# Counts ahead of the last output products, these products between the gathers, and an early SiLU

## The chip, the cores and the metric

The program runs on the 8 cores of one Trainium2 chip, one launch, no traffic between the cores. The metric is the device time of the slowest core, in microseconds (us). Engines: PE = TensorE, DVE = VectorE, ACT = ScalarE, POOL = GpSimd, SP = SyncE.

## The reference, cut to what matters

The input is x, 8 batches of 1024 tokens of 256 features, in float32. With `xn = layernorm(x)` the result is `x + attention(xn) + ffn(xn)`.

```python
# attention: per feature a decayed running sum over the tokens, then RMS norm, then o_w
S = lam * S + k * v_t;  o_t = q * S
o = o * rsqrt(mean(o * o) + EPS) * norm_weight
attention = o @ o_w.T
# ffn: a shared expert for every token ...
shared = silu(xf @ sw1.T) * (xf @ sw3.T) @ sw2.T
# ... and 2 of 8 routed experts, chosen by softmax scores, a bias and groups
counts = bincount(topk_idx)
routed_in = xf[flat_idx] * weights
routed_out = grouped(silu(grouped(routed_in, w1, counts)) * grouped(routed_in, w3, counts), w2, counts)
out = shared.at[flat_idx].add(routed_out)
```

`flat_idx` holds expert numbers from 0 to 7, and it is used as a row index. So `routed_in` has 16384 rows, but each is one of the rows 0 to 7 of `xf` times a weight, and all of the routed result is added to the rows 0 to 7. The `counts` of the experts cut the 16384 rows, in order, into 8 groups, one for each expert's weights.

## The kernel before, in words

Each core computes its own batch (1024 tokens) of the layer norm, the attention and the shared expert. Besides, all cores route all 8192 tokens, since the groups depend on the counts of all of them, and core c then adds up what goes to row c. Its last output is that one row (`row_y`).

Each engine runs its own list of instructions in order, and semaphores connect them. Nothing plans this at run time: the order in the text of each engine's block is the order of the work. The stages at the end of the kernel are these.

- **Up products and logits** (up to some 43 us): PE makes the gate and up products of the shared expert (L842) and the routing logits (L854); ACT squares and applies Silu; DVE scans the attention state.
- **Output products** (`o_part` and `d_part`, both through `out_products`, matmul on L899). The 8 tiles of 128 own tokens are cut into 4 parts of 2 tiles. `o_part(i)` multiplies the attention state by `wo` into PSUM bank 2, `d_part(i)` the shared expert's hidden values by `wdn` into bank 3. Each has one bank, so the next part waits until the one before is drained. A part is 8 instructions in the trace. ACT drains the parts 0 to 2 (`drain_o`, L408, and `drain_d`, L413); DVE adds part 3 straight from PSUM.
- **The row's own path**: ACT, PE and POOL make the row's own shared-expert and attention result (L986 to L1006, L1014 to L1036). `row_en` on POOL (L325) is the last input of the row products (`quarters`, L1024).
- **Ranks and counts.** DVE ranks the experts of each token, in two batches. ACT gives the softmax's exponentials for them (`router_exp`, L366). The result is `picked` (L672) and, a little later, each token's weight (L689 to L695). PE sums `picked` over all tokens with four bf16 matmuls (L1039) into `p_count`. DVE turns this into the group ends (L798, L800).
- **Weights, transposes, gathers, reduces.** The 64 blocks of 128 tokens are taken in 4 quarters. For a quarter q, `weights(q)` on DVE writes `ws` (L779 to L790), `weight_transposes(q)` on PE transposes it (four transposes, L1050, into bank 0), and the transposes are copied out to `ws_t[q]`: quarter 0 by ACT (L446), the others by DVE (`copy_weights`, L795). `gather(n)`, n from 0 to 7, two for each quarter, multiplies `ws_t` with the row's expert products (L1064); ACT applies Silu to the result (L451); `reduce(n)` on PE sums it up, weighted with `ws` (L1075, 16 instructions). A gather from n = 2 on waits until Silu n - 2 has read its PSUM buffer.
- **The end.** After `copy_weights(3)` DVE adds the output products to x for all 8 tiles (`add_parts`, `add_o`, `add_d`, L493 to L511), then copies the sum of the reduces (L819), and after three more short steps on PE and DVE the row is done (L824) and stored.

ACT's function tables: an automatic load (ACT_TABLE_LOAD) stands ahead of an activation whose function isn't in the table that is loaded. Copies appear under either table without a load of their own.

The order of PE's list around the change, before: `o_part(2)`, the transposition of `a_parts` (L1020), the row products (L1024), `d_part(2)`, `o_part(3)`, the counts (L1039), the first half of `d_part(3)`, `weight_transposes(0)`, the second half of `d_part(3)`, `gather(0)`, `gather(1)`, `weight_transposes(1)`, and then the loop over n: `gather(n + 2)`, in n = 0 and 2 a block of transposes, `reduce(n)`. ACT's list, before: Silu of the row (L399), a copy (L400), `router_exp(1)`, `drain_o(0)`, copies for the row (L419, L420), `drain_d(0)`, `drain_o(1)` and so on. `o_part(1)` on PE waits for both tiles of `drain_o(0)`. SP's and POOL's lists aren't touched, and no DMA moves.

Of the kernel before, what the change touches and what calls it, by code (L numbers as in the profile page):

```python
# [4 lines left out]
P = 128  # L5
# [9 lines left out]
NCH = TOKENS // CHUNK  # L15
CT = CHUNK // P
# [14 lines left out]
NB = len(BATCHES)  # L31
# [4 lines left out]
OT = NT * TT // OWN_PARTS  # L36
# [11 lines left out]
def build(nc, x_t, x_own, x_row, small, w_up, w_down, w_o, w1, w2, w3, identity, consts, out_own, out_row):  # L48
    f32, f32r, bf16, i32 = mybir.dt.float32, mybir.dt.float32r, mybir.dt.bfloat16, mybir.dt.int32
    ALU = mybir.AluOpType  # L50
    ACT = mybir.ActivationFunctionType
    AX = mybir.AxisListType
    V, G, A, T = nc.vector, nc.gpsimd, nc.scalar, nc.tensor
# [8 lines left out]
    with ctx:  # L62
        def sb(name, shape, dt=f32):
            return ctx.enter_context(nc.sbuf_tensor(name, shape, dt))

        def sem(name):
            return ctx.enter_context(nc.semaphore(name))
# [19 lines left out]
        e_sb = sb("e_sb", [P, KC, SEQ])  # L87
# [7 lines left out]
        wo = sb("wo", [P, KC, DIM])  # L95
# [18 lines left out]
        ones_b = sb("ones_b", [P, P], bf16)  # L114
# [8 lines left out]
        var_eps = sb("var_eps", [P, NT * TT])  # L123
        neg_mean = sb("neg_mean", [P, NT * TT])
        power = sb("power", [P, 1])
        rstd = sb("rstd", [P, NT * TT])
        shift = sb("shift", [P, NT * TT])

# [37 lines left out]
        picked = sb("picked", [P, NTT, E], bf16)  # L166
# [28 lines left out]
        o_bank, d_bank = bank[2], bank[3]  # L195
# [6 lines left out]
        p_count = bank[0][:, 0:P]  # L202
# [15 lines left out]
        rstd_step, power_set = sem("rstd_step"), sem("power_set")  # L218
# [6 lines left out]
        o_ready, o_drained, d_ready, d_drained = sem("o_ready"), sem("o_drained"), sem("d_ready"), sem("d_drained")  # L225
# [13 lines left out]
        scaled, picked_ready, row_ready = sem("scaled"), sem("picked_ready"), sem("row_ready")  # L239
        count_ready, count_sb, ends_sb = sem("count_ready"), sem("count_sb"), sem("ends_sb")  # L240
# [89 lines left out]
        def _(act):  # L330
# [32 lines left out]
            def router_exp(b):  # L363
                act.wait_ge(scaled, b + 1)
                at = slice(CT * BATCHES[b][0], CT * BATCHES[b][1])
                A.activation(prob[:, at, :], prob[:, at, :], ACT.Exp).then_inc(exp_ready, 1)  # L366
# [32 lines left out]
            A.activation(row_act[:, :], p_s[0:2 * SLOT, :], ACT.Silu).then_inc(row_silu, 1)  # L399
            A.activation(row_up[:, :], p_s[2 * SLOT:4 * SLOT, :], ACT.Copy).then_inc(row_silu, 1)  # L400
            router_exp(1)

            def drain_o(i):
                act.wait_ge(o_ready, i + 1)
                for t in range(OT):
                    n = OT * i + t
                    at = (TT * (n % 2)) + n // 2
                    A.activation(o_part_sb[:, n, :], o_bank[:, t * DIM:(t + 1) * DIM], ACT.Copy, scale=rms[:, at:at + 1])\  # L408
                        .then_inc(o_drained, 1)
# [417 lines left out]
        def _(pe):  # L827
# [67 lines left out]
            def out_products(bank_of, rows_of, w, tiles):  # L895

                for t in tiles:
                    for k in range(KC):
                        last = T.matmul(bank_of[:, t * DIM:(t + 1) * DIM], rows_of(t, k), w[:, k, :],  # L899
                                        start=(k == 0), stop=(k == KC - 1))  # L900
                return last

            def o_part(i):
                if i:
                    pe.wait_ge(o_drained, OT * i)
                out_products(o_bank, lambda t, k: e_sb[:, k, (OT * i + t) * P:(OT * i + t + 1) * P], wo, range(OT))\
                    .then_inc(o_ready, 1)

            def d_part(i, tiles=range(OT)):
                pe.wait_ge(h_ready, 2 * (i // 2) + 2)  # L910
                if i:
                    pe.wait_ge(d_drained, i)
                at = OT * (i % 2)
                last = out_products(d_bank, lambda t, k: gated[:, i // 2, k, (at + t) * P:(at + t + 1) * P], wdn, tiles)
                if OT - 1 in tiles:
                    last.then_inc(d_ready, 1)
# [9 lines left out]
            for k in range(KC):  # L926
                last = T.matmul(p_wg, avg[:, :], wg[:, k, :], start=(k == 0), stop=(k == KC - 1))
# [24 lines left out]
            for k in range(KC):  # L952
                last = T.transpose(p_row[:, k * E:k * E + E], row_n[:, k * P:(k + 1) * P], ident[0:E, 0:E])
# [30 lines left out]
            for k in range(KC):  # L984
                for c in range(4):
                    last = T.matmul(p_s[SLOT * c:SLOT * c + SLOT, :], row_x[:, k, :], wup[:, k, c * P:(c + 1) * P],  # L986
                                    start=(k == 0), stop=(k == KC - 1))
            last.then_inc(s_ready, 1)
            pe.wait_ge(o_scaled, KC)
            o_part(0)  # L990
            pe.wait_ge(row_sq_ready, 1)
            pe.wait_ge(row_prod, 1)
# [3 lines left out]
            pe.wait_ge(down_in, 16)  # L996
            d_part(0)
            o_part(1)

            pe.wait_ge(row_ht_ready, 2)  # L1000
            pe.wait_ge(w1_in, 32)
            pe.wait_ge(w3_in, 32)
            for k in range(KC):
                for c in range(4):
                    w = (w1_sb, w3_sb)[c // 2]
                    last = T.matmul(p_ab[SLOT * c:SLOT * c + SLOT, :], row_x[:, k, :],  # L1006
                                    w[:, k, 4 * (c % 2):4 * (c % 2) + 4, :].rearrange("p g h -> p (g h)"),
                                    start=(k == 0), stop=(k == KC - 1))
# [4 lines left out]
            for g in range(4):  # L1013
                last = T.transpose(p_ab_t[:, g * P:(g + 1) * P], ab_sb[:, g * P:(g + 1) * P], ident)  # L1014
            last.then_inc(ab_tr, 1)
            o_part(2)
            pe.wait_ge(zeros_set, 9)
            pe.wait_ge(a_step, 6)
            pe.wait_ge(h_ready, 4)
# [2 lines left out]
            def quarters(w, weights, start, stop):  # L1022
                for c in range(4):
                    last = T.matmul(p_y[SLOT * c:SLOT * c + w.shape[1], :], w, weights[:, c * QTR:(c + 1) * QTR],  # L1024
                                    start=start, stop=stop)
                return last
# [5 lines left out]
            for k in range(KC):  # L1032
                last = quarters(row_en[:, k, :], wo[:, k, :], False, k == KC - 1)
            last.then_inc(row_shared, 1)
            d_part(2)
            o_part(3)  # L1036
            pe.wait_ge(picked_ready, NB)
            for q in range(NCH):
                last = T.matmul(p_count, ones_b[:, :], picked[:, CT * q:CT * q + CT, :].rearrange("p t e -> p (t e)"),  # L1039
                                start=(q == 0), stop=(q == NCH - 1))  # L1040
            last.then_inc(count_ready, 1)
            d_part(3, [0])

            def weight_transposes(q):
                pe.wait_ge(ws_ready, 2 * q + 2)
                if q:
                    pe.wait_ge(ws_sb, q)
                for j in range(4):
                    t = CT * q + 4 * j
                    last = T.transpose(p_wst[:, j * P:(j + 1) * P],  # L1050
                                       ws[:, t:t + 4, :].rearrange("p t r -> p (t r)"), ident)
                last.then_inc(ws_tr, 1)

            def gather(n):

                q = n // 2
                pe.wait_ge(ws_sb, q + 1)
                if n == 0:
                    pe.wait_ge(a_ready, 4)
                if n >= 2:  # L1060
                    pe.wait_ge(row_act_ready, n - 1)
                for j in range(2):
                    at = (2 * n + j) % 4
                    last = T.matmul(z[n % 2][:, j * TILE:(j + 1) * TILE], ws_t[q][:, at * P:(at + 1) * P],  # L1064
                                    a_blk[:, :, :].rearrange("p t h -> p (t h)"), start=True, stop=True)
                last.then_inc(gathered, 1)

            def reduce(n):

                pe.wait_ge(row_act_ready, n + 1)  # L1070
                if n == 0:
                    pe.wait_ge(row_added, 1)
                for j in range(8):
                    c = j % 4
                    last = T.matmul(p_acc[SLOT * c:SLOT * c + SLOT, :], ws[:, 8 * n + j, :],  # L1075
                                    s_rows[:, n % ROW_BUFS, j * HID:(j + 1) * HID],
                                    start=(n == 0 and j < 4), stop=(n == NTT // 8 - 1 and j >= 4))
                last.then_inc(reduced, 1)

            weight_transposes(0)  # L1080
            d_part(3, [1])
            gather(0)
            gather(1)
            weight_transposes(1)
            for n in range(NTT // 8):
                if n + 2 < NTT // 8:
                    gather(n + 2)
                if n in (0, 2):
                    weight_transposes(n // 2 + 2)
                reduce(n)  # L1090
# [8 lines left out]
            for g in range(E):  # L1099
                last = quarters(h_row[:, g:g + 1], w2_sb[:, g, :], g == 0, g == E - 1)  # L1100
# [85 lines left out]
```

## Time and profile before

| | |
|---|---|
| median of 3 runs | 85.11 us |
| the runs | 84.68, 85.11, 86.1 us |
| the profiled execution | 84.5 us |
| its span, slowest core (core 7) | 82.7 us |
| spans of the cores | 81.5 to 82.7 us |
| granted TensorE clock, share of full | 1.0 on seven cores, 0.998 on core 1 |
| busy: PE, DVE, ACT, POOL | 89%, 70%, 56%, 12% of the span |

The span runs from the first to the last instruction of the slowest core; the time of an execution also has what lies around it. All rows are of core 7. In a timeline a row has the start, the time taken, the engine, the line, the operation and the tiles, and how many instructions were merged (x8); in square brackets stands how long the engine was idle before it and who ended that. Matmuls overlap, and their ends are modelled: the step from one group's start to the next one's start says more than the duration. PEld is PE's weight load.

### The profile page before, as it was taken

To read this page: it belongs to the slowest core of one execution; us is meant where nothing else is said; L and a number is where in the kernel's file an instruction comes from. 1 tells how busy PE (TensorE), PEld (TensorE's weight loads), DVE (VectorE), ACT (ScalarE), POOL (GpSimd) and SP (SyncE) were. 2 spreads that over 40 slices of the span, in tenths; PEclk is the share of its full clock that TensorE was granted. 3 is DMA by queue.
4 is the path that set the end of the run, shared out by engine and by line. 5 is a ranking of instruction groups with operands and counts; after the bars stand their busy time and mean duration, and the time that the engine had idled before them with its cause. 6 is when DMAs were issued, how large, how long until landed. Compare 5 with 4: busy or idle time off the path is not lost.

```text
span 82.7 us, 1890 instructions; the slowest of 8 cores (81.5 to 82.7 us)
## 1 busy us (share of the span) xinstructions
PE 73.9 (89%) x742; PEld 47.7 (58%) x742; DVE 58.0 (70%) x197; ACT 46.4 (56%) x65; POOL 9.8 (12%) x30
## 2 busy tenths in 40 slices
PE   3999499999979999999999999996995949999880
PEld 3998376553634544535538882784883716656560
DVE  2078993299993689999998999995029286599710
ACT  0335552999923999960856924267200993858000
POOL 6005763000000006100002000024000000000000
PEclk9999999999999999999999999999999999999999
DMA  0899999999999998799998000000000000003730
GB/s 17 213 213 271 340 301 277 333 353 366 359 315 317 349 307 320 183 256 234 285 291 309 8 0 0 0 0 0 8 0 4 0 0 0 0 0 109 279 135 1
DMA packets 4681, 13.96 MB, mean 169 GB/s; under 512 B 568, under 2 KB 832, under 8 KB 4544
## 3 DMA queue, kind: packets, MB, share of 16 engines
q1 hardware_dynamic: 4216, 13.63, 53.2%
q10 hardware_dynamic: 456, 0.21, 1.0%
q8 instruction: 6, 0.10, 0.5%
q14 instruction: 3, 0.02, 0.1%
HBM read 12.79 MB, written 1.05 MB: 167 GB/s over the span
## 4 chain that ended last, share of the span: by engine, by line
PE 59%; DVE 22%; DMA 6%; issue 3%; ACT 3%; POOL 2%; POOLq 0%; SPq 0%; DVEq 0%
PE pair L842 16%; PE pair L899 15%; PE pair L854 10%; DMA own<-x_own 6%; DVE e_sb L483 6%; DVE xt L516 3%; PE pair L1064 3%; PE pair L1050 3%; DVE own L496 2%; PE pair L1006 2%; DVE own L493 2%; PE pair L1024 2%; PE pair L833 2%; PE pair L921 1%; PE pair L1075 1%
## 5 line engine op out<-in xcount | busy, mean ns | idle before, releaser
L842 PE MATMUL pair<-xnt,wup 128*128 128x512 f32 x32 | 16.0, 611 | 0.0
L921 PE MATMUL pair<-ones 128*128 128x128 f32 x54 | 9.0, 327 | 1.3 <-DVE ones_b L700 1.3
L451 ACT ACTIVATE xt<-pair 128x1024 f32<-128x1024 f32 x8 | 8.1, 1025 | 2.6 <-PE pair L1064 2.6
L921 PEld LDWEIGHTS pair<-ones 128*128 128x128 f32 x54 | 8.2, 236 | 1.5 <-DVE ones_b L700 1.3
L842 PEld LDWEIGHTS pair<-xnt,wup 128*128 128x128 f32 x32 | 5.3, 189 | 5.0 <-issue 4.9
L899 PE MATMUL pair<-wdn,xn 128*128 128x256 f32 x32 | 8.1, 391 | 0.0
L899 PE MATMUL pair<-wo,e_sb 128*128 128x256 f32 x32 | 7.7, 382 | 0.0
L350 ACT ACTIVATE sq_b<-xt 128x2048 f32<-128x2048 f32 x4 | 7.4, 1902 | 0.0
L854 PE MATMUL pair<-xt,wgx 128*32 128x256 f32 x112 | 7.4, 382 | 0.0
L899 PEld LDWEIGHTS pair<-wdn,xn 128*128 128x128 f32 x32 | 5.7, 190 | 1.6 <-issue 0.8
L899 PEld LDWEIGHTS pair<-wo,e_sb 128*128 128x128 f32 x32 | 5.9, 190 | 0.9 <-issue 0.2
L1064 PE MATMUL pair<-a_blk,ws_tr_sb 128*128 128x512 f32 x16 | 5.6, 440 | 0.8 <-DVE ws_tr_sb L795 0.8
L350 ACT ACTIVATE sq<-xt 128x2048 f32<-128x2048 f32 x3 | 5.6, 1906 | 0.0
L854 PEld LDWEIGHTS pair<-xt,wgx 128*32 128x32 f32 x112 | 3.3, 109 | 3.4 <-issue 1.5
L1075 PE MATMUL pair<-xt,ws 128*32 128x128 f32 x128 | 4.9, 278 | 0.1
L795 DVE CAST ws_tr_sb<-pair 128x512 fp32r<-128x512 f32 x3 | 2.1, 691 | 3.5 <-PE pair L1050 3.5
L361 ACT ACTIVATE l_sb<-pair 128x512 f32<-128x512 f32 x2 | 1.2, 598 | 5.9 <-PE pair L854 5.9
L1075 PEld LDWEIGHTS pair<-xt,ws 128*32 128x32 f32 x128 | 3.1, 109 | 2.2 <-ACT xt L451 1.1
L854 PE MATMUL pair<-sq_b,wsq 128*32 128x256 f32 x64 | 4.2, 380 | 0.0
L413 ACT ACTIVATE xt<-pair 128x512 f32<-128x512 f32 x3 | 1.8, 598 | 3.7 <-PE pair L899 3.7
L373 ACT ACTIVATE xn<-own,shift,rstd 128x256 f32<-128x256 f32 x4 | 2.2, 595 | 3.0 <-POOL shift L302 3.0
L1050 PE MATMUL pair<-ident,ws 128*128 128x128 f32 x16 | 2.5, 279 | 1.4 <-DVE ws L790 1.4
(178 smaller groups left out, 128.5 us busy)
## 6 DMA issues: line engine op xcount, KB each, us to landing
xt<-x_t SPq DMA_DIRECT2D x7, 1024.0 KB, 17.4
xt<-w SPq DMA_DIRECT2D x4, 512.0 KB, 7.0
own<-x_own SPq DMA_DIRECT2D x4, 256.0 KB, 5.5
sq<-w SPq DMA_DIRECT2D x1, 1024.0 KB, 11.4
out_own<-own SPq DMA_DIRECT2D x4, 256.0 KB
wup<-w_up SPq DMA_DIRECT2D x1, 512.0 KB, 7.7
wdn<-w_down SPq DMA_DIRECT2D x1, 256.0 KB, 20.8
wo<-w_o SPq DMA_DIRECT2D x1, 256.0 KB, 17.7
```

The lines of the kernel that those rows point to most:

```text
L350: A.activation(sq_of[a][:, :, h * HALF:h * HALF + HALF], xt[:, :, HALF * j:HALF * j + HALF], ACT.Square).then_inc(sq_ready, 1)
L373: A.activation(xn[:, t, :], own[:, t, :], ACT.Identity, bias=shift[:, t:t + 1], scale=rstd[:, t:t + 1]).then_inc(xn_ready[i], 1)
L451: A.activation(s_rows[:, n % ROW_BUFS, :], z[n % 2][:, :], ACT.Silu).then_inc(row_act_ready, 1)
L483: V.tensor_tensor_scan(e_sb[:, k, TILE * i:TILE * i + TILE], lam[:, k:k + 1].to_broadcast([P, TILE]), xnt[:, i, k, :], start, ALU.mult, AL ...
L516: V.scalar_tensor_tensor(e_sq[:, k, :], e_sb[:, k, :], c_sq[:, k:k + 1], e_sb[:, k, :], ALU.mult, ALU.mult).then_inc(esq_ready, 1)
L842: last = T.matmul(up[i][2 * m + n], wup[:, k, cols], xnt[:, i, k, :], start=(k == 0), stop=(k == KC - 1))
L854: last = T.matmul(to[:, halves, :], w[:, SLOT * slot:SLOT * slot + SLOT], groups[:, c, halves, :], start=(start and j == 0), stop=(stop an ...
L899: last = T.matmul(bank_of[:, t * DIM:(t + 1) * DIM], rows_of(t, k), w[:, k, :], start=(k == 0), stop=(k == KC - 1))
L921: T.matmul(bank[6][:, 0:P], ones[:, :], ones[:, :], start=True, stop=True)
L1050: last = T.transpose(p_wst[:, j * P:(j + 1) * P], ws[:, t:t + 4, :].rearrange("p t r -> p (t r)"), ident)
L1064: last = T.matmul(z[n % 2][:, j * TILE:(j + 1) * TILE], ws_t[q][:, at * P:(at + 1) * P], a_blk[:, :, :].rearrange("p t h -> p (t h)"), sta ...
L1075: last = T.matmul(p_acc[SLOT * c:SLOT * c + SLOT, :], ws[:, 8 * n + j, :], s_rows[:, n % ROW_BUFS, j * HID:(j + 1) * HID], start=(n == 0 a ...
```

## The change

The four count matmuls move from behind `o_part(3)` to behind `o_part(2)`. `o_part` can now be given a single tile. The halves of `o_part(3)` and `d_part(3)` move: one half of o behind `weight_transposes(0)`, the other behind `gather(1)`, one half of d behind `weight_transposes(1)`, the other behind `gather(2)`. And ACT applies Silu to one column (`power`, into `silu_first`, which nothing reads) behind `router_exp(1)`, which puts the load of Silu's table there.

```diff
--- before.py
+++ after.py
@@ -123,6 +123,7 @@
         var_eps = sb("var_eps", [P, NT * TT])
         neg_mean = sb("neg_mean", [P, NT * TT])
         power = sb("power", [P, 1])
+        silu_first = sb("silu_first", [P, 1])
         rstd = sb("rstd", [P, NT * TT])
         shift = sb("shift", [P, NT * TT])
 
@@ -399,6 +400,8 @@
             A.activation(row_act[:, :], p_s[0:2 * SLOT, :], ACT.Silu).then_inc(row_silu, 1)
             A.activation(row_up[:, :], p_s[2 * SLOT:4 * SLOT, :], ACT.Copy).then_inc(row_silu, 1)
             router_exp(1)
+            act.wait_ge(power_set, 1)
+            A.activation(silu_first[:, :], power[:, :], ACT.Silu)
 
             def drain_o(i):
                 act.wait_ge(o_ready, i + 1)
@@ -900,11 +903,12 @@
                                         start=(k == 0), stop=(k == KC - 1))
                 return last
 
-            def o_part(i):
+            def o_part(i, tiles=range(OT)):
                 if i:
                     pe.wait_ge(o_drained, OT * i)
-                out_products(o_bank, lambda t, k: e_sb[:, k, (OT * i + t) * P:(OT * i + t + 1) * P], wo, range(OT))\
-                    .then_inc(o_ready, 1)
+                last = out_products(o_bank, lambda t, k: e_sb[:, k, (OT * i + t) * P:(OT * i + t + 1) * P], wo, tiles)
+                if OT - 1 in tiles:
+                    last.then_inc(o_ready, 1)
 
             def d_part(i, tiles=range(OT)):
                 pe.wait_ge(h_ready, 2 * (i // 2) + 2)
@@ -1014,6 +1018,11 @@
                 last = T.transpose(p_ab_t[:, g * P:(g + 1) * P], ab_sb[:, g * P:(g + 1) * P], ident)
             last.then_inc(ab_tr, 1)
             o_part(2)
+            pe.wait_ge(picked_ready, NB)
+            for q in range(NCH):
+                last = T.matmul(p_count, ones_b[:, :], picked[:, CT * q:CT * q + CT, :].rearrange("p t e -> p (t e)"),
+                                start=(q == 0), stop=(q == NCH - 1))
+            last.then_inc(count_ready, 1)
             pe.wait_ge(zeros_set, 9)
             pe.wait_ge(a_step, 6)
             pe.wait_ge(h_ready, 4)
@@ -1033,13 +1042,6 @@
                 last = quarters(row_en[:, k, :], wo[:, k, :], False, k == KC - 1)
             last.then_inc(row_shared, 1)
             d_part(2)
-            o_part(3)
-            pe.wait_ge(picked_ready, NB)
-            for q in range(NCH):
-                last = T.matmul(p_count, ones_b[:, :], picked[:, CT * q:CT * q + CT, :].rearrange("p t e -> p (t e)"),
-                                start=(q == 0), stop=(q == NCH - 1))
-            last.then_inc(count_ready, 1)
-            d_part(3, [0])
 
             def weight_transposes(q):
                 pe.wait_ge(ws_ready, 2 * q + 2)
@@ -1078,13 +1080,17 @@
                 last.then_inc(reduced, 1)
 
             weight_transposes(0)
-            d_part(3, [1])
+            o_part(3, [0])
             gather(0)
             gather(1)
+            o_part(3, [1])
             weight_transposes(1)
+            d_part(3, [0])
             for n in range(NTT // 8):
                 if n + 2 < NTT // 8:
                     gather(n + 2)
+                if n == 0:
+                    d_part(3, [1])
                 if n in (0, 2):
                     weight_transposes(n // 2 + 2)
                 reduce(n)
```

## Rows read from the trace of the kernel before

**Rows 1.** Chain of waits, in order of time: start, us, what.
```profile
71.91 0.69 DVE ws_tr_sb L795
...
78.04 0.21 DVE acc_sb L819
```
**Rows 2.** Waits from 50 us on: engine, line, releaser, us in total, times, longest.
```profile
PE pair L1050 <- DVE ws L790: 1.4, 2, 1.0
...
PE pair L1064 <- DVE ws_tr_sb L795: 0.8, 1, 0.8
PE pair L1024 <- POOL row_en L325: 0.6, 1, 0.6
```
**Rows 3.** Timeline of PE from 50 us to the end.
```profile
56.02 0.27 PE L1020 MATMUL pair<-ident,a_parts 128*128 128x128 f32 x1
...
57.50 1.99 PE L899 MATMUL pair<-wdn,xn 128*128 128x256 f32 x8
...
61.06 0.39 PE L1039 MATMUL pair<-picked,ones_b 128*128 128x128 bf16 x4
...
64.70 1.20 PE L1064 MATMUL pair<-a_blk,ws_tr_sb 128*128 128x512 f32 x4
65.74 0.60 PE L1050 MATMUL pair<-ident,ws 128*128 128x128 f32 x4
67.13 0.72 PE L1064 MATMUL pair<-a_blk,ws_tr_sb 128*128 128x512 f32 x2 [0.79 <-DVE ws_tr_sb L795]
...
69.47 0.72 PE L1064 MATMUL pair<-a_blk,ws_tr_sb 128*128 128x512 f32 x2
70.12 0.65 PE L1075 MATMUL pair<-xt,ws 128*32 128x128 f32 x16
70.69 0.74 PE L1064 MATMUL pair<-a_blk,ws_tr_sb 128*128 128x512 f32 x2
71.27 0.60 PE L1050 MATMUL pair<-ident,ws 128*128 128x128 f32 x4
71.80 0.64 PE L1075 MATMUL pair<-xt,ws 128*32 128x128 f32 x16
```
**Rows 4.** Timeline of DVE from 36 us on.
```profile
54.84 0.42 DVE L672 TENSOR_TENSOR picked<-rank,cst 128x256 bf16<-128x256 bf16 x1
...
56.87 0.19 DVE L695 TENSOR_TENSOR row_wl<-row_w,row_wh 128x32 f32<-128x32 f32 x1
61.48 0.29 DVE L798 TENSOR_REDUCE count<-pair 128x8 f32<-128x128 f32 x1 [4.42 <-PE pair L1039]
...
63.01 0.28 DVE L790 TENSOR_TENSOR ws<-hot,row_wl 128x128 f32<-128x128 f32 x1
...
66.37 0.69 DVE L795 CAST ws_tr_sb<-pair 128x512 fp32r<-128x512 f32 x1 [1.75 <-PE pair L1050]
```
**Rows 5.** Timeline of ACT from 36 us on.
```profile
44.48 0.28 ACT L400 ACTIVATE row_up<-pair 64x128 f32<-64x128 f32 x1
44.78 1.28 ACT L366 ACT_TABLE_LOAD   x1
46.09 0.45 ACT L366 ACTIVATE prob<-prob 128x288 f32<-128x288 f32 x1
46.56 0.84 ACT L408 ACTIVATE xt<-pair,rms 128x256 f32<-128x256 f32 x2
...
47.40 0.18 ACT L420 ACTIVATE row_rms<-pair 128x1 f32<-128x1 f32 x1
...
64.66 1.28 ACT L451 ACT_TABLE_LOAD   x1
65.96 2.95 ACT L451 ACTIVATE xt<-pair 128x1024 f32<-128x1024 f32 x3
```
**Rows 6.** Timeline of PE from 43.5 to 50.5 us.
```profile
46.51 1.99 PE L899 MATMUL pair<-wdn,xn 128*128 128x256 f32 x8
48.34 1.89 PE L899 MATMUL pair<-wo,e_sb 128*128 128x256 f32 x8
```

## The prediction

> **What bounds the kernel now.** I read the chain of waits first, from its end. Behind the copy of the accumulator at 78.04 us there is only the short path to the last row sum, which the change doesn't touch. The last stretch ahead of it is DVE's run from the copy of the fourth weight block (71.91) to that copy: 6.13 us of adds back to back, nothing late in between [rows 1]. So whatever starts that copy sets the end. It starts when PE has issued `weight_transposes(3)`, 71.27 to 71.87 [rows 3]. Everything that PE does before this point counts, microsecond for microsecond; what it does after it has 0.6 us of room, because the reduces end before DVE is free.
>
> Second, the waits from 50 us on. PE stands idle for three reasons only: 1.4 us in two waits for DVE's weights (`ws`), 0.8 for DVE's copy of the transposed weights, 0.6 for POOL's `row_en` [rows 2]. Third, the timeline of DVE shows why the first of these exists: DVE had `picked` at 55.26 and its last preparation at 57.06, and then idled 4.42 us until the counts came from PE at 61.48, because `d_part(2)` and `o_part(3)` stood ahead of them in PE's order; from the counts to the first weights it takes 61.48 to 63.29 [rows 4].
>
> Fourth, ACT. The gathers' Silu needs its table, and that load stands at 64.66 to 65.94, in front of the first Silu [rows 5]. But the gather that would need that Silu's result, at 67.13, was ended by DVE's copy, not by ACT [rows 2, 3]: the load costs nothing where it is.
>
> **The change part by part.** I follow PE from the start of `d_part(2)` (57.50) to the start of `weight_transposes(3)` (71.27): 13.77 us before [rows 3].
>
> *Counts ahead.* Four small matmuls now issue behind `o_part(2)`, ahead of the transposition of `a_parts` at 56.02 [rows 3]. Right behind it PE idles 0.6 us for POOL [rows 2], so the count, 0.39 for its four in the old place [rows 3], lies under that idle: cost 0, and 0.39 if that cover were gone. They add a wait for `picked_ready` in PE's order, behind which stand the transposition, the row products and `d_part(2)`; `picked` is there at 55.26 and PE comes at 56.02 or later, so it is met. DVE gets its counts when it is free, at 57.1 or so, and has `ws` 1.81 later (63.29 minus 61.48), near 58.9, and the second block's weights at most another 1.81 later. Both of the PE's waits for `ws` are gone, and DVE then idles instead, which costs nothing.
>
> *The products in between.* Nothing is added: the 8 instructions of `o_part(3)` and the 8 of `d_part(3)` are cut into halves and set where PE had waited for a copy. Steps from start to start: a part of 8 takes 1.83 (46.51 to 48.34) [rows 6], so a half 0.92; a block of transposes 0.53 (71.27 to 71.80); the first two gathers 1.04 (64.70 to 65.74); later a gather 0.65 ahead of a reduce (69.47 to 70.12), 0.58 ahead of transposes (70.69 to 71.27); a reduce 0.57 (70.12 to 70.69) [rows 3]. In the new order: `d_part(2)` 1.83, transposes 0.53, half o 0.92, two gathers 1.04, half o 0.92, transposes 0.53, half d 0.92, gather(2) 0.65, half d 0.92, transposes 0.53, reduce(0) 0.57, gather(3) 0.65, reduce(1) 0.57, gather(4) 0.58: 11.16 us against 13.77. Gain 2.61, if no wait comes back.
>
> What is late next? A gather needs the copied transposes. By DVE that took 1.39 from the start of the transposes to the gather (65.74 to 67.13) [rows 3]; the new cover is transposes and a half part, 0.53 + 0.92 = 1.45. It holds, by 0.06. The same cover stands for the first block, which ACT copies behind its `drain_d(2)`. The third and fourth blocks' weights need DVE's copy of the block before (0.69) and at most the 1.81 above, 2.50 [rows 4]; between `weight_transposes(1)` and `(2)` PE now has 3.55 us of work, between `(2)` and `(3)` 2.90: covered. The Silus, 0.98 each (2.95 for 3) [rows 5], are paced by the gathers.
>
> *Silu's table early.* Here I see a price. The load and a Silu of one column go into ACT's order behind the second Exp, which ends at 46.54. What stood there is `drain_o(0)`, 46.56 to 47.40 [rows 5], and PE's `o_part(1)`, which starts at 48.34 [rows 6], waits for it. Now: load 46.56 to 47.84, the one-column Silu (no such row: between nothing and the 0.28 of a 64x128 copy; nearest the one-column copy, 0.18) to 48.05, drain 48.07 to 48.91 [rows 5]. `o_part(1)` starts at 48.95 instead of 48.34, and a part that starts after a wait has its first weight load bare, 1.99 instead of 1.89 [rows 6]: 0.61 + 0.10 = 0.71 later. PE is on the path from there on, and the one idle stretch behind it (0.6, for POOL) hangs on ACT and POOL work that itself waits for PE, so it moves along. At 64.66 the load saves nothing, as shown, and in the new order it would have had o, transposes and d (2.37) behind the gathers to hide 1.28 plus one Silu.
>
> How long a table load holds ACT is the place to weigh a rule. In the row, the load starts 0.02 behind the activation before it (44.76 to 44.78) and the Exp starts 0.03 behind its end (46.06 to 46.09) [rows 5]: 1.28 in all. The Trainium skill ("ScalarE: Activation LUTs", What ACT_TABLE_LOAD costs) charges a switch of tables 2.66 us, because it counts a drain of 1.38 as well; by that the delay would be 2.09, and the gain 0.52. The trace shows no such drain around the load at 44.78, so I take the row.
>
> **Sum.** 2.61 minus 0.71 is 1.90 us. The profiled execution took 84.5 (span 82.7 and 1.8 around it), so 82.6 by its measure. The three runs shown lie 0.2, 0.6 and 1.6 above it; with 0.3 for that, 82.9.
>
> **The rivals.**
> - *The early load is free* (B): something I don't see lets `o_part(1)` start on time, or the load isn't done where the line stands. Then 2.61 whole: 84.5 - 2.61 + 0.3 = 82.2. Against it: ACT's rows stand back to back there and PE's wait is explicit.
> - *The load holds ACT twice as long* (C): a drain, or a second load for the copies behind it, costs another 1.28. Delay 1.99, gain 0.62: 84.2. Against it: the plain copy after a Silu, at 44.48, stands without a load of its own, and the load at 44.78 has no gap around it [rows 5].
> - *The waits come back* (D): the two covers of 1.45 against 1.39 fail, since ACT's copy queues behind another drain, or DVE's comes late. Say each gather waits 0.4 and shows its bare weight load of 0.10: 1.0 lost, gain 0.9: 83.9. For it: the margin is 0.06 by rows. Against it: before, the copy had nearly the same cover.
> - *Slower, by the count's wait* (E): PE works in order, and the count stops it until all ranks are picked. Place: ahead of the transposition at 56.02, 56.73 with the early load's delay. Margin 1.47 after 55.26, and some 0.4 of the idle for POOL. From 82.9 to the 85.1 of before are 2.2 us, so it decides from a ranking that comes 1.47 + 0.4 + 2.2 = 4.1 us later; from 5.8 us on the kernel is over 2% slower, 86.8 or more. Against it: the Exp that the ranking needs stands ahead of the load on ACT, so nothing in the change delays DVE.
> - *It does nothing* (F): DVE's run of adds begins no earlier, because `weight_transposes(3)` is held by something that moves with neither: 85.1. Against it: its weights depend only on counts and copies, which all come earlier.
>
> **How the numbers follow.** My forecast (82.9, its own range 82.3 to 83.5) gets 0.47, B 0.15, C 0.11, D 0.20, E 0.03, F 0.04. A measurement of this kernel tells about 2%, 1.7 us, from no change; that bound is 83.4. Faster by over 2%: nine tenths of the forecast (0.42), all of B (0.15) and a quarter of D (0.05), 0.62. Slower: 0.03. The rest, 0.35, within 2%. The range takes in B with a little below it (81.9) and goes up to C (84.3).
>
> **What would show it.** Right: a load at about 46.6 and none before the gathers; `o_part(1)` some 0.6 later than before behind a wait for `drain_o`; DVE's counts at about 57.1; PE's waits for `ws` gone; `weight_transposes(3)` near 69.4 and DVE's adds still 6.1 us behind it, still what ends last before the accumulator's copy. Wrong: no PE idle ahead of `o_part(1)` (B), a gap or second load on ACT (C), PE waiting for a copy ahead of gather(0) or gather(2) (D), PE waiting for `picked` (E), or the adds no longer on the chain.

## The result, and the profile after

The changed kernel is faster: 82.65 us, the median of 4 runs, against 85.6 for the kernel before, run beside it. The ratio is 0.9729, with a 95% interval of 0.9702 to 0.9755. These medians are over all runs, while the ratio leaves out the slow ones, two of the 4 before (86.1 and 86.99) and one of the 4 after (84.22, where one core had a granted clock of 0.979), and so compares 82.6 with 84.9. The forecast was 82.9. The profiled execution took 82.7 us, its span is 80.9.

The rows are of core 3. On this core the work began later than on the core shown before: `d_part(0)` starts at 47.05, against 46.51 [rows 6], 0.54 later; already its first transfer, of x, took 5.84 us, against 5.28 there. So what follows compares steps, not clock readings.

The chain of waits, in order of time (start, us, what), around its new piece and around its end:

```profile
47.09 1.28 ACT L404
48.38 0.20 ACT silu_first L404
48.60 0.85 ACT xt L411 x2
...
49.49 1.99 PE pair L902 x8
...
69.69 0.45 PE pair L1052 x4
70.16 0.69 DVE ws_tr_sb L798
...
76.29 0.21 DVE acc_sb L822
```

The early table load and the one-column Silu are on the chain now, in front of `drain_o` (L411) and `o_part(1)` (L902). The end is built as before [rows 1]: the fourth transposes, and then DVE's copy of them (0.69) and its adds, 6.13 us together (70.16 to 76.29), up to the accumulator's copy.

PE's waits and its weight load's from 44 us on (engine, line, releaser: us in total, times, longest):

```profile
PE pair L902 <- ACT xt L411: 0.4, 1, 0.4
PE pair L1033 <- POOL row_en L326: 0.4, 1, 0.4
PEld pair L1066 <- DVE ws_tr_sb L798: 0.3, 1, 0.3
...
PEld pair L1066 <- ACT ws_tr_sb L449: 0.3, 1, 0.3
```

The waits for DVE's `ws`, 1.4 us before, and for its copy, 0.8 [rows 2], are gone from PE. A wait of 0.4 for `drain_o` is new. The two lines of PEld say that the weights of gather(0) and gather(2) came a little late, 0.3 each; PE itself shows no idle time there, as it still had the product before them to finish.

The timeline of PE, same kernel (start, us, engine, line, operation, tiles, count, and the idle time before it):

```profile
47.05 1.99 PE L902 MATMUL pair<-wdn,xn 128*128 128x256 f32 x8
49.49 1.99 PE L902 MATMUL pair<-wo,e_sb 128*128 128x256 f32 x8 [0.44 <-ACT xt L411]
...
57.26 0.39 PE L1023 MATMUL pair<-picked,ones_b 128*128 128x128 bf16 x4
...
58.72 1.99 PE L902 MATMUL pair<-wdn,xn 128*128 128x256 f32 x8
60.55 0.60 PE L1052 MATMUL pair<-ident,ws 128*128 128x128 f32 x4
60.99 1.03 PE L902 MATMUL pair<-wo,e_sb 128*128 128x256 f32 x4
61.89 1.20 PE L1066 MATMUL pair<-a_blk,ws_tr_sb 128*128 128x512 f32 x4
...
63.79 0.60 PE L1052 MATMUL pair<-ident,ws 128*128 128x128 f32 x4
64.23 1.03 PE L902 MATMUL pair<-wdn,xn 128*128 128x256 f32 x4
65.17 0.73 PE L1066 MATMUL pair<-a_blk,ws_tr_sb 128*128 128x512 f32 x2
65.74 1.03 PE L902 MATMUL pair<-wdn,xn 128*128 128x256 f32 x4
...
69.52 0.60 PE L1052 MATMUL pair<-ident,ws 128*128 128x128 f32 x4
```

`o_part(1)` starts 2.44 after `d_part(0)` (47.05 to 49.49) instead of 1.83 [rows 6], and then takes 1.99 instead of 1.89: 0.71 later, as worked out. From `d_part(2)` (58.72) to `weight_transposes(3)` (69.52) PE needs 10.80 us, against 13.77 before [rows 3]. From `d_part(0)` to the accumulator's copy it is 29.24 (47.05 to 76.29) against 31.53 (46.51 to 78.04 [rows 1, 6]), 2.29 less, which is the 2.3 us of the ratio.

And the timeline of DVE:

```profile
55.38 0.42 DVE L675 TENSOR_TENSOR picked<-rank,cst 128x256 bf16<-128x256 bf16 x1
...
57.69 0.29 DVE L801 TENSOR_REDUCE count<-pair 128x8 f32<-128x128 f32 x1
...
59.22 0.28 DVE L793 TENSOR_TENSOR ws<-hot,row_wl 128x128 f32<-128x128 f32 x1
...
64.43 0.69 DVE L798 CAST ws_tr_sb<-pair 128x512 fp32r<-128x512 f32 x1 [3.60 <-PE pair L1052]
```

DVE has no wait for the counts any more, 4.42 before [rows 4]: the row at 57.69 shows no idle time ahead of it. From there to the first weights it takes 1.81, as before. The idle time has moved behind the second block's weights: 3.6 us until the second transposes come.

The first Silu of the gathers, in the timeline of ACT, has no table load ahead of it any more; ACT was idle there:

```profile
62.66 1.94 ACT L454 ACTIVATE xt<-pair 128x1024 f32<-128x1024 f32 x2 [0.82 <-PE pair L1066]
```

### The profile page after: what moved, and what is told of

It reads as the page before. It is cut to its first block, busy times and chain, and to the rows that moved or that the text cites. A ratio compares the mean times of both kernels' runs of the same rounds, so it can differ in the third digit from the quotient of the medians.

```text
span 80.9 us, 1891 instructions; the slowest of 8 cores (79.7 to 80.9 us)
## 1 busy us (share of the span) xinstructions
PE 74.1 (92%) x742; PEld 48.3 (60%) x742; DVE 58.0 (72%) x197; ACT 46.3 (57%) x66; POOL 9.8 (12%) x30
## 4 chain that ended last, share of the span: by engine, by line
DVE 40%; PE 36%; DMA 7%; ACT 5%; issue 4%; POOL 3%; SPq 0%; POOLq 0%; DVEq 0%
PE pair L902 12%; DMA own<-x_own 7%; DVE e_sb L486 6%; PE pair L845 6%; PE pair L1066 4%; DVE xt L519 3%; DVE own L499 2%; PE pair L1010 2%; PE pair L1052 2%; DVE own L496 2%; PE pair L1033 2%; PE pair L836 2%; DVE newton_t L574 2%; ACT L404 2%; PE pair L925 2%
## 5 line engine op out<-in xcount | busy, mean ns | idle before, releaser
L925 PE MATMUL pair<-ones 128*128 128x128 f32 x54 | 9.6, 344 | 1.3 <-DVE ones_b L703 1.3
L925 PEld LDWEIGHTS pair<-ones 128*128 128x128 f32 x54 | 8.8, 253 | 1.5 <-DVE ones_b L703 1.3
L902 PE MATMUL pair<-wo,e_sb 128*128 128x256 f32 x32 | 7.9, 386 | 0.4 <-ACT xt L411 0.4
L902 PE MATMUL pair<-wdn,xn 128*128 128x256 f32 x32 | 8.0, 389 | 0.0
L902 PEld LDWEIGHTS pair<-wo,e_sb 128*128 128x128 f32 x32 | 5.8, 190 | 1.7 <-ACT xt L411 0.8
L902 PEld LDWEIGHTS pair<-wdn,xn 128*128 128x128 f32 x32 | 5.8, 190 | 1.7 <-issue 0.8
L411 ACT ACTIVATE xt<-pair,rms 128x256 f32<-128x256 f32 x6 | 2.5, 470 | 2.2 <-PE pair L902 2.2
L343 ACT ACTIVATE xnt<-pair 128x512 f32<-128x512 f32 x4 | 2.2, 594 | 2.8 <-PE pair L836 2.8
```

The costliest lines, as they stand in the source:

```text
L343: A.activation(xnt[:, i, k, :], tp[i][k], ACT.Copy).then_inc(xnt_ready, 1)
L925: T.matmul(bank[6][:, 0:P], ones[:, :], ones[:, :], start=True, stop=True)
```

## The experiments

The theory: counts ahead and products between the gathers give about 2.6 to 3 us together, and the early Silu takes 0.7 of it back. The rivals: the early load is worth its place; one of the two other parts does it all. Each kernel was timed beside the kernel before on the same chip, and ratios are to that kernel, 84.5 to 84.6 us there.

**Without the early Silu.**

```diff
...
             router_exp(1)
-            act.wait_ge(power_set, 1)
-            A.activation(silu_first[:, :], power[:, :], ACT.Silu)
```

> The changed kernel without the one-column Silu. Theory (the early load costs 0.7 us on PE's path and saves nothing later): the load stands again ahead of the first gather's Silu, o_part(1) starts about 0.6 us earlier against d_part(0), with no wait for drain_o, and the time is 0.7 us under the changed kernel's: near 82.0 where that is 82.65, a ratio to before of about 0.965. Rival (the early load pays for itself, since a late load would hold the first Silu and with it the gathers): PE waits for a Silu between gather(1) and reduce(1), and the time is the changed kernel's or up to 1.3 us above.

Measured: 81.43 us, ratio 0.9637 (0.9617 to 0.9657), 0.0092 below the changed kernel's ratio, which is 0.8 us. The load is back in front of the gathers' Silu, in the timeline of ACT:

```profile
60.58 1.28 ACT L451 ACT_TABLE_LOAD   x1
61.87 1.94 ACT L451 ACTIVATE xt<-pair 128x1024 f32<-128x1024 f32 x2
```

And these are all the waits of PE from 45 us on:

```profile
PE pair L1030 <- POOL row_en L325: 0.4, 1, 0.4
PE pair L1098 <- DVE acc_sb L819: 0.3, 1, 0.3
```

The Silu starts right behind the load, and yet no line of PE waits for a Silu: the gather that needs the first result has half a part, transposes and half a part ahead of it. The rival falls.

**Nothing but the early Silu**, added to the kernel before.

```diff
+        silu_first = sb("silu_first", [P, 1])
...
             router_exp(1)
+            act.wait_ge(power_set, 1)
+            A.activation(silu_first[:, :], power[:, :], ACT.Silu)
```

> The kernel before with nothing but the one-column Silu added behind router_exp(1). Theory: o_part(1) starts 0.6 to 0.7 us later, everything behind it moves along, the load that is gone ahead of the gathers frees nothing: 0.7 us slower than before, ratio about 1.008. Rival (the table load was worth moving): PE's waits ahead of gather(2) shrink by up to 0.7 us and the ratio is 1.000 or below.

Measured: 85.17 us, ratio 1.0085 (1.0054 to 1.0116): 0.7 us slower. PE's waits:

```profile
PE pair L1053 <- DVE ws L793: 1.5, 2, 1.0
PE pair L1067 <- DVE ws_tr_sb L798: 0.8, 1, 0.8
...
PE pair L902 <- ACT xt L411: 0.4, 1, 0.4
```

The first two stand as they stood [rows 2], 1.5 and 0.8, so the load that is gone from there frees nothing; the third is the new one. Added or taken away, the early Silu costs 0.7 to 0.8 us.

**Counts ahead, products in their old places.**

```diff
             d_part(2)
+            o_part(3)
+            d_part(3, [0])
...
             weight_transposes(0)
-            o_part(3, [0])
+            d_part(3, [1])
             gather(0)
             gather(1)
-            o_part(3, [1])
             weight_transposes(1)
-            d_part(3, [0])
             for n in range(NTT // 8):
                 if n + 2 < NTT // 8:
                     gather(n + 2)
-                if n == 0:
-                    d_part(3, [1])
```

> The changed kernel with the halves of o_part(3) and d_part(3) put back where they were before; counts ahead and the early Silu stay. Theory (two halves of the gain: the counts remove PE's wait for the first weights, the products between cover the copies): the wait ahead of weight_transposes(0) is gone, the waits ahead of gather(2) and weight_transposes(2), 0.8 and 0.5 us before, stay or grow; 1.2 to 1.6 us above the changed kernel, near 84.1, ratio about 0.989. Rival (the counts alone do it, the copies would be hidden anyway): no wait there, ratio about 0.973 as in the changed kernel.

Measured: 83.65 us, ratio 0.9892 (0.9871 to 0.9913). PE's waits for DVE:

```profile
PE pair L1068 <- DVE ws_tr_sb L798: 0.8, 1, 0.8
PE pair L1054 <- DVE ws L793: 0.5, 1, 0.5
```

Of the two waits for `ws` the first is gone and the second stays, 0.5, and so does the one for the copy, 0.8. From 1.0085, the early Silu alone, to 0.9892 are the counts' 1.6 us; from there to 0.9729 the cover's 1.4. Neither part does it all.

**Products between, counts behind `d_part(2)`.** The four count matmuls and their wait move from behind `o_part(2)`:

```diff
             o_part(2)
-            pe.wait_ge(picked_ready, NB)
-            for q in range(NCH):
-                last = T.matmul(p_count, ones_b[:, :], picked[:, CT * q:CT * q + CT, :].rearrange("p t e -> p (t e)"),
-                                start=(q == 0), stop=(q == NCH - 1))
-            last.then_inc(count_ready, 1)
...
             d_part(2)
+            pe.wait_ge(picked_ready, NB)
+            for q in range(NCH):
+                last = T.matmul(p_count, ones_b[:, :], picked[:, CT * q:CT * q + CT, :].rearrange("p t e -> p (t e)"),
+                                start=(q == 0), stop=(q == NCH - 1))
+            last.then_inc(count_ready, 1)
```

> The changed kernel with the four count matmuls put back behind d_part(2); the products stay between the gathers. Theory: nothing is left to cover DVE's way from the counts to the first weights, so PE waits some 1.8 to 2.1 us ahead of weight_transposes(0), and the time is about 2.1 us above the changed kernel, near 84.8, ratio about 0.997. Rival (the products between are the change, the counts' place doesn't matter): ratio about 0.975.

Measured: 86.16 us, ratio 1.0193 (1.0171 to 1.0215). The direction was the theory's, the size wasn't: by the ratios 1.9 us more than expected. The wait itself is as forecast, 1.91 us, in PE's timeline on core 4, the slowest:

```profile
62.42 0.66 PE L1052 MATMUL pair<-ident,ws 128*128 128x128 f32 x4 [1.91 <-DVE ws L793]
...
64.17 2.27 PE L1066 MATMUL pair<-a_blk,ws_tr_sb 128*128 128x512 f32 x4
```

The products behind it are stretched: the first gathers take 2.27, where they took 1.20 [rows 3]. The busy time by stretches of core 4 says why (stretch, length, busy time of each engine with instructions, then the granted TensorE clock, DMA share, GB/s):

```profile
core 4: us, PE busy (x) PEld busy (x) DVE busy (x) ACT busy (x) POOL busy (x), PEclk, DMA share, GB/s
...
62.00:63.00 1.00, 0.58 (x5) 0.58 (x6) 0.93 (x5) 0.00 (x0) 0.00 (x0) 1.00 0.02 8
63.00:64.00 1.00, 1.00 (x4) 0.82 (x3) 0.69 (x3) 0.60 (x1) 0.00 (x0) 0.50 0.00 0
...
65.00:66.00 1.00, 1.00 (x4) 0.81 (x3) 0.00 (x0) 0.38 (x1) 0.00 (x0) 0.50 0.00 0
...
67.00:68.00 1.00, 1.00 (x8) 0.90 (x7) 0.17 (x1) 0.56 (x1) 0.00 (x0) 1.00 0.00 0
```

PE was idle until 62.42, and still at the full clock when it went on. From 63 to 66 us the granted clock is half (1.2 of 2.4 GHz), between 66 and 67 it rises (0.79), and from 67 on it is full again. Core 2 of the same execution, with the same 1.9 us of waiting, keeps it:

```profile
63.00:64.00 1.00, 1.00 (x6) 0.68 (x5) 0.59 (x3) 0.60 (x1) 0.00 (x0) 1.00 0.00 0
...
65.00:66.00 1.00, 1.00 (x9) 0.87 (x8) 0.00 (x0) 1.00 (x2) 0.00 (x0) 1.00 0.00 0
```

Core 2 has a span of 82.7 us and core 4 of 84.3. The slowest core sets the time, and in each of the 4 executions between one and seven cores had a mean clock of 0.98, so none of the 4 shows this order at the full clock throughout. To test that the wait was the cause, it was filled.

**The same with the wait filled.**

```diff
             last.then_inc(count_ready, 1)
+            keep_clock(6)
```

> products_between_only with six products of ones behind the counts, 1.6 us of PE work that fills most of the 1.9 us in which PE waited for DVE's first weights; their result is overwritten. Theory (the 1.7 us that products_between_only took beyond what was expected come from the granted clock, which fell on some cores behind that wait): the clock stays at 1.0 on all cores, the spans are near 82.6 and the ratio is 0.997. Rival (something else in that order lowers the clock or costs the time): clocks of 0.98 on some cores and a ratio of 1.015 or more.

Measured: 84.49 us, ratio 1.0008 (0.9987 to 1.0029), and a mean clock of 0.997 or more on every core in all of 10 executions. PE's timeline on core 1, the slowest:

```profile
58.52 1.99 PE L902 MATMUL pair<-wdn,xn 128*128 128x256 f32 x8
...
60.58 1.56 PE L925 MATMUL pair<-ones 128*128 128x128 f32 x12
62.65 0.65 PE L1053 MATMUL pair<-ident,ws 128*128 128x128 f32 x4 [0.51 <-DVE ws L793]
...
63.99 1.20 PE L1067 MATMUL pair<-a_blk,ws_tr_sb 128*128 128x512 f32 x4
```

The idle time is down to 0.51, and the gathers take 1.20 again. So 1.6 of the 1.9 us were the clock's and not the order's, the same 1.6 by which the spans of core 2 and core 4 differ. At 1.0008 it is 0.3 us above the expected 0.997. Most of that is a cost of the order that was put too low: `d_part(2)` to `weight_transposes(0)` takes 4.13 (58.52 to 62.65) where the changed kernel takes 1.83 (58.72 to 60.55), 2.30 more and not 2.1. The two runs were made on different chips; on the chip of the first, the kernel before and the other three kernels kept a clock of 0.997 or more in 25 of 26 executions, so the chip alone doesn't explain it, but the unfilled wait was not run on the second chip.

**The early Silu where ACT is idle.** Behind `drain_d(0)`, three places down ACT's order:

```diff
             router_exp(1)
-            act.wait_ge(power_set, 1)
-            A.activation(silu_first[:, :], power[:, :], ACT.Silu)
...
             drain_d(0)
+            act.wait_ge(power_set, 1)
+            A.activation(silu_first[:, :], power[:, :], ACT.Silu)
             drain_o(1)
```

> The changed kernel with the one-column Silu moved three places down ACT's order, behind drain_d(0), where ACT stands idle 1.1 us for o_part(1). Theory (it is the delay of drain_o(0), not the load, that costs): the load and the Silu take 1.5 us there, drain_o(1) comes some 0.4 us later, nobody on PE waits for it before o_part(2), so the time is that without the early Silu: ratio to before 0.964. Rival (any delay of ACT in that stretch reaches PE through the row's own path): 0.4 us or more above that, 0.968 to 0.973.

Measured: 81.48 us, ratio 0.963 (0.9606 to 0.9654), the same as without it. ACT's timeline:

```profile
49.17 1.28 ACT L424 ACT_TABLE_LOAD   x1
50.46 0.20 ACT L424 ACTIVATE silu_first<-power 128x1 f32<-128x1 f32 x1
50.57 0.82 ACT L409 ACTIVATE xt<-pair,rms 128x256 f32<-128x256 f32 x2
...
61.44 1.94 ACT L454 ACTIVATE xt<-pair 128x1024 f32<-128x1024 f32 x2 [0.82 <-PE pair L1066]
```

The load takes the same 1.28 and `drain_o(1)` (50.57) starts only behind it, 0.3 later than before (50.27), but PE shows no wait for that, and the rival's 0.968 or more is not reached. The gathers' Silu has no load ahead of it, and gains nothing by that. So it is the place in front of `drain_o(0)` that costs, not the load.

**Adds early.** No early Silu, and the first add moved into DVE's idle time:

```diff
             router_exp(1)
-            act.wait_ge(power_set, 1)
-            A.activation(silu_first[:, :], power[:, :], ACT.Silu)
...
+            add_parts(slice(0, 4))
             copy_weights(1)
...
             copy_weights(3)
-            add_parts(slice(0, 4))
             add_parts(slice(4, 6))
```

> The changed kernel without the early Silu, and with the first add_parts (tiles 0 to 3, 2.4 us) moved ahead of copy_weights(1), where DVE now stands idle 3.1 us. Theory (DVE's adds behind the fourth copy set the end only because they come late, and PE's last reduce ends some 0.6 us ahead of them): the accumulator's copy then waits for PE's last reduce, 0.6 us earlier, near 80.9 us, ratio about 0.957. Rival 1 (the adds delay copy_weights(1) and with it gather(2)): PE waits there and the ratio is 0.964 or above. Rival 2 (stores of the first half that go out earlier, or something after the adds, set the end): ratio 0.964.

Measured: 80.91 us, ratio 0.9569 (0.9544 to 0.9594): faster than both kernels. DVE's timeline:

```profile
60.35 1.22 DVE L493 TENSOR_TENSOR own<-own,xt 128x1024 f32<-128x1024 f32 x1
61.67 1.23 DVE L496 TENSOR_TENSOR own<-own,xt 128x1024 f32<-128x1024 f32 x1
63.34 0.69 DVE L795 CAST ws_tr_sb<-pair 128x512 fp32r<-128x512 f32 x1 [0.43 <-PE pair L1049]
...
72.05 0.69 DVE L511 TENSOR_TENSOR own<-own,pair 128x512 f32<-128x512 f32 x1
74.57 0.29 DVE L819 COPY acc_sb<-pair 128x128 f32<-128x128 f32 x1 [1.84 <-PE pair L1074]
```

The two adds end 0.43 before the second transposes, so nothing is late, and at the end DVE waits 1.84 for PE's last reduce. The adds no longer set the end: from 57.05 to the last row sum the chain of waits now runs over PE, with one step on ACT, the last Silu. PE shows no wait for a copy, so both rivals fall.

## Why the prediction was right, point by point

- *What bounds the end.* DVE's fourth copy and the adds behind it, 6.13 us, started by `weight_transposes(3)`: the same after, and by 2.3 us nearer to the start of `d_part(0)`, so rival F is out. Moving part of the adds shows it too: 0.957 against 0.964, 0.6 us, which is the room that PE was said to have.
- *Counts ahead, cost nothing.* Behind the counts PE still idles 0.4 for POOL, where it was 0.6: the count fills the gap, and from `o_part(2)` to `d_part(2)` it takes 3.19 us, against 3.21 before. `picked` was met (55.80, PE's counts at 57.26), so rival E did not happen. The wait of 1.9 us ahead of `weight_transposes(0)` that came back when the counts stood behind `d_part(2)` also shows what the place is worth.
- *Products between.* Worked out as 11.16, measured as 10.80. Some terms were a little large: transposes ahead of a product 0.44 instead of 0.53, twice; gather(2) ahead of a product 0.57 instead of 0.65; the four halves 0.86 to 0.94 instead of 0.92, 0.11 in sum. The others came within 0.02. The steps that were too large had been taken from rows in which something else followed.
- *The covers, 1.45 against 1.39.* This step missed: the margin of 0.06 wasn't there. With transposes of 0.44 the cover is about 1.30 (0.44 + 0.86), and the gathers start 1.34 (60.55 to 61.89) and 1.38 (63.79 to 65.17) behind their transposes, each 0.05 behind the end of its copy (61.84 on ACT, 65.12 on DVE). So the copies set both starts. PEld waited 0.3 for each, but PE was still at the product before, and what it cost is small: the halves ahead of gather(0) and gather(2) take 0.90 and 0.94 where the other two take 0.86 and 0.87, some 0.1 us in sum. Rival D had the place right and the price wrong, 1.0; without the products the waits are back.
- *The early Silu.* 0.71 worked out, 0.71 in the trace, 0.7 to 0.8 by the two experiments. The load is 1.28 and the Silu starts 0.01 behind it (47.09 to 48.38), so neither a drain nor a second load stands there, and rival C is out. The Trainium skill ("ScalarE: Activation LUTs", What ACT_TABLE_LOAD costs) puts a switch of tables at 2.66 us with a drain; the trace doesn't agree, its row has 1.28, and the row holds for this kernel. Rival B is out by the new wait. That the load saves nothing at its old place was argued before and is shown now.
- *Sum.* 1.90 forecast; the ratio says 2.3. The difference is the 0.36 of the products' terms, in which two errors offset each other in part: steps taken some 0.5 too large, and the 0.1 of the late weights put at nothing. The chance given to a gain of over 2% was 0.62, held down by a margin of 0.06 that wasn't there; that its loss cost so little was not foreseen.
- *Slips that changed nothing.* The work between `weight_transposes(1)` and `(2)` is 3.02 us by the forecast's own terms, not 3.55, which counts transposes twice; measured it is 2.82 (63.79 to 66.61), still above the 2.50 needed. The 6.13 us holds 0.69 of copy besides the adds. And PE has a fourth wait from 50 us on, 0.3 for the accumulator's copy, in both kernels.

What I did not see ahead: the price of a long wait of PE isn't only the wait. No step of the forecast rested on it, but the bound of E, where PE would stand still for microseconds, took the wait alone.

## What to carry to other kernels

When an engine works in order, move what another engine is waiting for ahead of what nobody waits for, and put the latter where the first would wait next; the work is the same, and three waits go. A table load moved early is free only if nobody waits for what it delays: look at what the row behind it feeds. And after a gain look at which engine is idle now: here 3.6 us on DVE took the adds that had set the end.

## What the hardware showed that was not expected

With 1.9 us of idle PE behind `d_part(2)`, the granted clock fell on some of the cores (to half for over 3 us on the one shown), not on all, in each of 4 executions, and cost the slowest core 1.6 us on top of the wait; with the wait cut to 0.5 by filler products no core's mean was under 0.997 in 10 of 10. The kernel before, with waits of at most 1.0 us there [rows 2], kept it too in its profiled execution. This wait is not all that can bring such a fall: one core had a mean clock of 0.979 in one of the 4 executions of the changed kernel (84.22 us), and one of 0.98 in one of the 6 with nothing but the early Silu (86.91 us), and there is no trace of either. Why some cores keep the clock through the same wait stays open.
